# Silu of z in the state stage, a tile-by-tile way from scan output to statistics, and experts in other slots

### What is the reference?

```python
xn = layernorm(x)
u, z = split(rmsnorm(xn) @ in_proj_w + in_proj_b)          # 256 channels each
u = silu(causal_conv1d(u))                                  # 4 taps
dt = clip(softplus(...u...), 0.001, 0.1); b = tanh(u @ b_w); c = tanh(u @ c_w)
h[t] = exp(dt[t] * a) * h[t-1] + dt[t] * u[t] * b[t]        # for each of 16 states
y[t] = sum over states(h[t] * c[t]) + u[t] * d
r = xn + (y * silu(z)) @ out_proj_w + out_proj_b
x = x + layernorm(r)
xt = layernorm(x); logits = xt @ Wg                         # top 2 of 8, renormalised softmax
out = sum over experts(combine[e] * (relu(xt @ W1[e]) @ W2[e]))
x = x + layernorm(out)
```

### Which lines change?

Silu of z (`silu_z`, with its tanhs) moves from the scan of the second part into the state stage, where the middle part of c (`mid_c`) goes one state later. For each 128-token tile the transposed y and its projection lie in one PSUM bank of their own, three banks for the three tiles; gating, projection, the add of the residual and the statistics follow tile by tile, where one semaphore released a whole part before. In `WHEN`, the first part's pieces get earlier slots, the exponentials of the routing stand ahead of the fourth expert's relu, and the first expert of the second part stands ahead of the first part's last expert's output.

```diff
+        Y_TILES = [CHAIN, GB, GA[:, 0:T]]
...
-        def yT_of(j, h):
-
-            if H * SUB[j] <= T:
-                return CHAIN[:, h * SUB[j]:(h + 1) * SUB[j]]
-            return [CHAIN, GB][h][:, 0:SUB[j]]
+        def yT_of(t):
+
+            return Y_TILES[t][:, 0:inner]
+
+        def projected(t):
+
+            return Y_TILES[t][:, inner:inner + d_model]
...
+        EXPERTS_LAST = [17.02] + [17.4 + 0.2 * e for e in range(1, n_exp)]
         WHEN = {
-            "take_y": (0, 16.05), "transpose_y": (1, 16.2), "times_z": (1.5, 16.2), "project_out": (2, 16.4),
-            "add_x0": (3, 16.4), "rstd_r": (3.5, 16.4), "add_x": (4, 16.6), "look_y": (8, 16.65), "rstd_y": (8.5, 16.65),
-            "silu_z": (1, LAST + 1), "keep_clock": (3, 4), "complete": (17.15, 17.9),
-            "transpose_x1": (5, 16.58), "take_xn1T": (5, 16.58), "gate": (6.5, 16.7), "rank": (10, 17), "exp_logits": (12, 16.72),
-            "weigh": (13, 17.15),
-            "expert_in": list(zip((6, 7.5, 10.5, 13.5, 15.5, 16.25, 16.55, 16.75), (17.4 + 0.2 * e for e in range(n_exp)))),
-            "relu": list(zip((6, 7.5, 10.5, 13.5, 15.5, 16.25, 16.55, 16.75), (17.4 + 0.2 * e for e in range(n_exp)))),
-            "expert_out": list(zip((9, 12, 15, 16.05, 16.5, 16.6, 17.05, 17.2), (17.7 + 0.2 * e for e in range(n_exp)))),
-            "mix": list(zip((14.5, 16.1, 16.3, 16.5, 16.7, 17.1, 17.25, 17.3), (17.7 + 0.2 * e for e in range(n_exp)))),
+            "take_y": (-2, 16.05), "transpose_y": (1, 16.2), "times_z": (1.2, 16.2), "project_out": (2, 16.4),
+            "add_x0": (2.2, 16.4), "rstd_r": (3, 16.4), "add_x": (4.2, 16.6), "look_y": (7, 16.65), "rstd_y": (7.5, 16.65),
+            "keep_clock": (2.5, 3.5), "complete": (17.15, 17.9),
+            "transpose_x1": (4.5, 16.58), "take_xn1T": (4.5, 16.58), "gate": (5.5, 16.7), "rank": (9, 17), "exp_logits": (9.5, 16.72),
+            "weigh": (12, 17.15),
+            "expert_in": list(zip((5, 6.2, 8.8, 10.8, 13.2, 15.6, 16.25, 16.55), EXPERTS_LAST)),
+            "relu": list(zip((5, 6.2, 8.8, 10.8, 13.2, 15.6, 16.25, 16.55), EXPERTS_LAST)),
+            "expert_out": list(zip((7.6, 9.6, 12.2, 14.6, 16.05, 16.5, 16.6, 17.05), (17.7 + 0.2 * e for e in range(n_exp)))),
+            "mix": list(zip((14.5, 15.5, 16.1, 16.3, 16.5, 16.7, 17.1, 17.3), (17.7 + 0.2 * e for e in range(n_exp)))),
...
-                          (9, lambda: squares_dt(OWN, 0)), (9, lambda: squares_dt(OWN, 1)), (13, mid_c),
-                          (12, lambda: z_half(0)), (13, lambda: z_half(1))]
+                          (9, lambda: squares_dt(OWN, 0)), (9, lambda: squares_dt(OWN, 1)), (14, mid_c),
+                          (12, lambda: z_half(0)), (12, lambda: z_tanh(0)), (13, lambda: z_half(1)), (13, lambda: z_tanh(1))]
...
-            pieces += [(-15 + 2 * h, LAST + 1, lambda j, h=h: z_tanh(h)) for h in range(H)]
...
             def project_out(j):
-                pe.wait_ge(g_ready, j + 1)
                 for t in range(ST[j]):
+                    pe.wait_ge(g_ready, tiles_to(j) + t + 1)
                     for h in range(H):
-                        last = mm(tile(CHAIN, t), tile(g[j][:, h * SUB[j]:(h + 1) * SUB[j]], t), rest("wout", h * P, P),
+                        last = mm(projected(t), tile(g[j][:, h * SUB[j]:(h + 1) * SUB[j]], t), rest("wout", h * P, P),
                                   start=h == 0, stop=h == H - 1)
-                last.then_inc(proj_done, 1)
+                    last.then_inc(proj_done, 1)
...
-                          (10, lambda: dt_of(OWN, 0)), (10, lambda: dt_of(OWN, 1)), (13, dtu_own), (13, low_c)]
+                          (10, lambda: dt_of(OWN, 0)), (10, lambda: dt_of(OWN, 1)), (13, silu_z), (13, dtu_own), (13, low_c)]
...
             def times_z(j):
                 dve.wait_ge(zs2_ready, 1)
-                dve.wait_ge(yT_done, j + 1)
-                for h in range(H):
-                    last = ve.tensor_tensor(g[j][:, h * SUB[j]:(h + 1) * SUB[j]], yT_of(j, h), part(half(zs2, h), j), ALU.mult)
-                last.then_inc(g_ready, 1)
+                for t in range(ST[j]):
+                    dve.wait_ge(yT_done, tiles_to(j) + t + 1)
+                    ve.tensor_tensor(halves(g[j])[:, :, t * P:(t + 1) * P], halves(yT_of(t)),
+                                     halves(zs2[:, :])[:, :, AT[j] + t * P:AT[j] + (t + 1) * P], ALU.mult).then_inc(g_ready, 1)
 
             def add_x0(j):
-                dve.wait_ge(proj_done, j + 1)
                 dve.wait_ge(x0b_ready, 1)
-                ve.tensor_tensor(r[j][:, :], CHAIN[:, 0:SUB[j]], part(x0b, j), ALU.add).then_inc(r_ready, 1)
-                dve.wait_ge(r_ready, j + 1)
-                stats("r", j, ST[j], lambda t: tile(r[j], t))
+                for t in range(ST[j] + 1):
+                    if t < ST[j]:
+                        dve.wait_ge(proj_done, tiles_to(j) + t + 1)
+                        ve.tensor_tensor(tile(r[j], t), projected(t), tile(part(x0b, j), t), ALU.add).then_inc(r_ready, 1)
+                    if t:
+                        dve.wait_ge(r_ready, tiles_to(j) + t)
+                        last = ve.bn_stats(st["r"][j][:, 6 * (t - 1):6 * t], tile(r[j], t - 1))
+                last.then_inc(bn["r"], 1)
+                aggregate("r", j, ST[j])
...
-            pieces = [(*WHEN["silu_z"], lambda j: silu_z()), (*WHEN["times_z"], times_z), (*WHEN["add_x0"], add_x0), (*WHEN["add_x"], add_x),
+            pieces = [(*WHEN["times_z"], times_z), (*WHEN["add_x0"], add_x0), (*WHEN["add_x"], add_x),
```

More of the change, by code:

```diff
@@ L821, in transpose_y @@
                     for h in range(H):
-                        yT = transpose(tile(yT_of(j, h), t), ysb[j][:, t * inner + h * P:t * inner + (h + 1) * P])
-                yT.then_inc(yT_done, 1)
+                        yT = transpose(tile(yT_of(t), h), ysb[j][:, t * inner + h * P:t * inner + (h + 1) * P])
+                    yT.then_inc(yT_done, 1)
             def project_out(j):
-                pe.wait_ge(g_ready, j + 1)
                 for t in range(ST[j]):
+                    pe.wait_ge(g_ready, tiles_to(j) + t + 1)
                     for h in range(H):
-                        last = mm(tile(CHAIN, t), tile(g[j][:, h * SUB[j]:(h + 1) * SUB[j]], t), rest("wout", h * P, P),
+                        last = mm(projected(t), tile(g[j][:, h * SUB[j]:(h + 1) * SUB[j]], t), rest("wout", h * P, P),
                                   start=h == 0, stop=h == H - 1)
-                last.then_inc(proj_done, 1)
+                    last.then_inc(proj_done, 1)
             def transpose_x1(j):
@@ L901, in stats, with aggregate @@
                 last.then_inc(bn[kind], 1)
+                aggregate(kind, i, n)
+            def aggregate(kind, i, n):
                 dve.wait_ge(bn[kind], i + 1)
```

### Where does the old version spend its time?

How to read it: one execution, slowest core, us unless ns; L and a number is a source line. 1 busy time by engine, 2 the same in 40 slices (tenths; PEclk the granted TensorE clock), 3 DMA queues, 4 the chain that set the end, 5 groups by cost and what they waited for, 6 DMA issues and landing times.

```text
span 158.7 us, 2585 instructions; the slowest of 8 cores (158.0 to 158.7 us)
## 1 busy us (share of the span) xinstructions
PE 110.6 (70%) x476; PEld 68.8 (43%) x478; DVE 133.8 (84%) x307; ACT 91.5 (58%) x219; POOL 88.2 (56%) x89
## 2 busy tenths in 40 slices
PE   5989799954910310258677686967989879999970
PEld 2443333312200100045546364756558658778960
DVE  3688859999998996999999999997699973768742
ACT  3158455678999749765767546386048823333320
POOL 4329031799999979999967699900303000110462
PEclk9999999996555555555555555697899999999997
DMA  3810029999829943000000610000000000000001
GB/s 75 232 51 2 0 91 359 310 273 318 260 82 375 302 149 155 2 0 0 2 0 0 219 45 0 4 2 2 0 0 2 0 6 0 0 4 0 0 17 51
DMA packets 4027, 13.45 MB, mean 85 GB/s; under 512 B 374, under 2 KB 1926, under 8 KB 2988
## 3 DMA queue, kind: packets, MB, share of 16 engines
q1 hardware_dynamic: 4012, 13.29, 26.0%
HBM read 12.95 MB, written 0.34 MB: 84 GB/s over the span
## 4 chain that ended last, share of the span: by engine, by line
PE 37%; DVE 21%; issue 20%; ACT 14%; POOL 3%; DVEq 1%; ACTq 1%; POOLq 0%
PE Y L707 11%; PE HT L859 6%; DVE hc L1111 6%; PE G L871 5%; DVE hs L1098 4%; ACT Y L627 4%; PE CB L871 2%; PE HT L713 2%; PE Y L829 2%; PE HT L761 2%; PE Y L713 2%; DVE db L1081 2%; ACT CB L627 1%; POOL db L480 1%; ACT G L627 1%
## 5 line engine op out<-in xcount | busy, mean ns | idle before, releaser
L707 PE MATMUL Y<-fw,hc 128*128 128x128 f32 x128 | 28.4, 370 | 14.1 <-DVE hc L1111 14.1
L500 POOL TENSOR_TENSOR db<-dtu,b_bc 128x768 f32<-128x768 f32 x16 | 28.9, 1832 | 4.8 <-DVE hs L1098 3.5
L707 PEld LDWEIGHTS Y<-fw,hc 128*128 128x128 f32 x128 | 21.4, 194 | 23.4 <-issue 22.4
L480 POOL TENSOR_TENSOR db<-dtu,b_bc 128x1024 f32<-128x1024 f32 x8 | 18.9, 2362 | 1.3 <-DVE dtu L1043 0.9
L859 PE MATMUL HT<-xn1T,w_sb 128*128 128x384 f32 (+1 forms) x64 | 16.5, 383 | 0.0
L416 POOL TENSOR_SCALAR rs_r<-mv_r 128x3 f32<-128x3 f32 (+1 forms) x2 | 0.7, 344 | 25.7 <-DVE mv_r L904 25.7
L1098 DVE TENSOR_TENSOR_SCAN hs<-HT,db 128x770 f32<-128x770 f32 x8 | 14.0, 1754 | 0.0
L1098 DVE TENSOR_TENSOR_SCAN hs<-G,db 128x770 f32<-128x770 f32 x8 | 14.0, 1750 | 0.0
L477 POOL TENSOR_TENSOR db<-dtu,b_bc 128x512 f32<-128x512 f32 x8 | 10.5, 1314 | 6.0 <-DVE dtu L1040 6.0
L664 ACT ACTIVATE hT<-HT 128x384 f32<-128x384 f32 x16 | 7.7, 489 | 10.4 <-PE HT L859 10.3
L871 PE MATMUL G<-w_sb,hT 128*128 128x128 f32 x96 | 13.0, 279 | 0.4 <-ACT hT L660 0.4
(11 more groups left out here) (185 smaller groups left out, 262.3 us busy)
## 6 DMA issues: line engine op xcount, KB each, us to landing
b_bc<-b_rows SPq DMA_DIRECT2D x6, 1024.0 KB, 8.6
b_bc<-b_rows SPq DMA_DIRECT2D x4, 512.0 KB, 4.4
w_sb<-w SPq DMA_DIRECT2D x2, 1024.0 KB, 18.6
rw<-rest_w SPq DMA_DIRECT2D x1, 513.5 KB, 6.2
dtu<-c_rows SPq DMA_DIRECT2D x1, 512.0 KB, 3.9
u_own<-c_rows SPq DMA_DIRECT2D x1, 512.0 KB, 4.8
fw<-first_w SPq DMA_DIRECT2D x1, 327.0 KB, 3.9
xt<-x_before SPq DMA_DIRECT2D x1, 256.0 KB, 2.6
```

The costliest lines, as they stand in the source:

```text
L480: last = gp.tensor_tensor(halves(big(db, s)), halves(dtu[BEFORE][:, :]), b_bc[:, s * T:(s + 1) * T].unsqueeze(1).to_broadcast([P, H, T]), ...
L500: gp.tensor_tensor(halves(flat_db(n))[:, :, 1:], of_sub(dtu[OWN], j), part(b_bc[:, s * T:(s + 1) * T], j).unsqueeze(1).to_broadcast([P, H, ...
L707: return mm(dst, src, first("ident"), start=start, stop=stop, is_transpose=True)
```

### How long did it take before?

| what | value |
|---|---|
| time, median of 3 runs | 161.19 us (160.69 to 166.27) |
| time of the profiled execution | 160.44 us |
| its span, slowest core | 158.7 us (cores 158.0 to 158.7) |
| VectorE busy | 133.8 us (84%) |
| TensorE matmuls busy | 110.6 us (70%) |
| ScalarE busy | 91.5 us (58%) |
| GpSimd busy | 88.2 us (56%) |
| chain that ended last | TensorE 37%, VectorE 21%, issue 20%, ScalarE 14% |

### Did it help?

Change in run time: -2.9%.

The changed kernel took 156.26 us (median of 4, 156.21 to 156.70) against 161.28 us for the kernel before (median of 4, 160.69 to 166.27): a ratio of 0.9706, 95% interval 0.9672 to 0.9741, so 4.7 us (4.2 to 5.3 us) faster.

The account below looks back on a forecast made before the run. VectorE was taken to set the pace until near 131 us, TensorE from 133 to 147 us, then a chain of small steps. Terms 0.4 - 1.2 - 0.5 - 3.0 + 1.8 = -2.5 us gave 158.7 us, range 156.6 to 161.2 us.

Parts of the forecast that it names:

- the +1.8 us for the expert in the scan stretch: Scan stretch: one expert enters, with a mix of some 0.9 us, where TensorE has 2.3 us free; +1.8 us.
- the +0.4 us for Silu in the state stage: State stage, before the scans: taking in Silu of z and two tanhs on ScalarE was counted as +0.4 us.
- -1.2 us for Silu: Right behind the scan output: Silu of z, 1.22 us on VectorE, leaves this place; -1.2 us later.
- -0.5 us for the tiles: Scan output to residual, tile by tile: VectorE's projection wait mostly goes, smaller instructions give back about 0.4 us; net -0.5 us.
- the wait of 1.16 us: Scan output to residual: VectorE's wait for the projection, 1.16 us, which should mostly go with tiles.
- An expert was to take 3.0 us out of TensorE's stretch behind the scans: Stretch that TensorE bounds, 133 to 147 us: one expert leaves, 1.54 us in and 1.50 us out; -3.0 us.
- The strongest way to the other side: Scans: experts ahead of transposes that free VectorE's three product buffers stall them; Silu's 1.22 us paid in full; 161.8 us.

### Why was the prediction wrong?

The direction was right, the size was not: 2.5 us were forecast, 4.7 us measured, and 156.26 us lies below the range of 156.6 to 161.2 us. A gain of over 2% had been given a chance of 0.32, less than a time within 2%. The main cause of the outcome is that TensorE, with nearly the same work to do, stands less between the copy of the first part's scan output and VectorE's last instruction: 5.21 us where it had stood for 8.34 us, in a path that fell from 50.07 to 46.48 us. The new slots are the largest piece: put alone into the kernel before they shorten the path by 1.77 us, and with all old slots put back into the changed kernel it is 2.93 us longer. Of the 2.93 us, 1.03 us are lost already when only the slots of the first part's way to its experts are the old ones; the slots of routing and of the experts were not separated. The rest comes from tiles and Silu: with the new slots in, the tiles took 1.36 us off the path with Silu left in its old place and 1.81 us with Silu moved.

The steps that failed are two terms of the sum: the +1.8 us for the expert in the scan stretch, where 0.83 us were measured, and the +0.4 us for Silu in the state stage, where -0.28 us were measured. The two terms of the way from scan output to the first expert, -1.2 us for Silu and -0.5 us for the tiles, come to the -1.77 us that the way lost, but by luck: each was wrong in its size and its reason.

Term by term, on cores at the full granted clock:

- **The state stage was to pay 0.4 us for Silu; it became 0.28 us shorter.** This term had the wrong sign. From making dt to the first scan it took 12.53 us before and 12.25 us after, on every core. The 2.32 us that ScalarE stood and the 0.94 us that VectorE then waited were read rightly; that the added 1.15 us (Silu and dt times u took 1.73 + 1.21 us, dt times u alone 1.79 us) fits into VectorE's waits whole was not believed. These were more than the 0.94 us: VectorE stood for 1.32 us of this section before, 0.34 us of it ahead of an earlier product, and for 0.06 us after. Putting Silu, its tanhs and the middle part of c back brought the 12.53 us back. Whether Silu's place or the later place of the middle part of c brings the 0.28 us was not separated.
- **Silu was to give 1.2 us on the way; it gave nothing by itself.** The way by whole parts took 10.49 us with Silu in it and 10.45 us without: VectorE's 1.22 us lay beside the copy and the transposes of y, for which it would have waited 1.28 us. The small wait of 0.17 us behind Silu had hidden this. With tiles the move was worth 0.47 us on the way.
- **The tiles were to give 0.5 us; they gave 1.27 us on the way** (10.49 to 9.22 us, new slots, Silu in its old place). The basis was wrong too: the wait of 1.16 us that was read as their gain stands on the slowest core alone, whose clock had fallen during the projection. The other seven cores show the same instruction without a wait: when VectorE came to its slot, behind a scan, the projection was done. What had to go was that slot: with tiles, Silu moved and the old slots of the way it takes 9.67 us, with the new ones 8.75 us. With whole parts at the new slots a wait of 0.98 us for the projection does appear on a core at the full clock, and it is this one that the tiles take away.
- **An expert was to take 3.0 us out of TensorE's stretch behind the scans; from the copy of the second part's scan output to the end it became 2.66 us shorter** (23.48 to 20.82 us). This term was sized well.
- **The scan stretch was to grow by 1.8 us; it grew by 0.83 us** (16.08 to 16.91 us, from the first expert to the copy of the second part's scan output). The 2.3 us that TensorE had free there were named, but the 1.8 us came without a working: an expert's 3.0 us less these 2.3 us gives 0.7 us, near what was measured. TensorE was busy for 14.43 of 16.07 us before and 16.91 of 16.91 us after: the idle time was filled to the end. VectorE, which was to set the pace until the scans end, was busy for 14.91 us of it after, with one more mix, and did not come to set it.

The sum is -0.28 - 1.77 + 0.83 - 2.66 = -3.88 us, the way counted as one. The strongest way to the other side, experts that hold up the scans' product buffers, is not in the changed kernel's trace: between 105 and 132 us VectorE waited 0.94 us for transposes and at most 0.3 us for anything else, and by the profile never for TensorE to free a product buffer.

In the profiled executions the slowest cores' spans differ by 4.1 us: 3.88 us by this sum, and about 0.2 us in the first part's scan (medians of the cores). The times of all executions differ by 4.7 us (4.2 to 5.3). One core of the kernel before lost 1.1 us on the way to a fallen clock and became the slowest of its execution, though only 0.2 us above the next (158.7 against 158.5 us); none of the changed kernel's eight lost anything there in its profile. What such falls make of the times of the other executions was not measured, so some 0.6 us of the 4.7 us stay open.

### What carries over to other kernels?

Where an engine with fixed work bounds the end of a kernel, count its idle time in the stretch ahead of it: it tells about how much earlier slots for its work can bring. Here it was 1.64 us, filled whole, and the new slots alone made the path 1.77 us shorter. An instruction that stands ahead of a short wait may cost nothing: look at what the next instruction would have waited for without it, not at the instruction's length. Changes along one chain do not add: on the way to the first expert the tiles with Silu moved brought 0.62 us at the old slots (10.52 to 9.90 us) and 1.74 us at the new ones (10.49 to 8.75 us), the new slots brought nothing for whole parts, and moving Silu brought 0.04 us with whole parts and 0.47 us with tiles.

### What did the runs show of the hardware?

The clock differs from core to core in one execution. Twelve matmuls of the projection, in the kernel before, on the slowest core and on another, and VectorE's add behind them on the other; then the granted clock of the slowest core, microsecond by microsecond (stretch, length, busy time by engine, clock, DMA).

```profile
108.48 2.67 PE L829 MATMUL Y<-rw,gates 128*128 128x128 f32 x12 [1.09 <-DVE gates L1118]
```

```profile
109.34 1.58 PE L829 MATMUL Y<-rw,gates 128*128 128x128 f32 x12 [1.09 <-DVE gates L1118]
...
111.09 0.56 DVE L1124 TENSOR_TENSOR r<-Y,x0b 128x384 f32<-128x384 f32 x1
```

```profile
core 6: us, PE busy (x) PEld busy (x) DVE busy (x) ACT busy (x) POOL busy (x), PEclk, DMA share, GB/s
...
107.00:108.00 1.00, 0.39 (x4) 0.15 (x2) 0.83 (x3) 1.00 (x6) 0.00 (x0) 1.00 0.00 0
108.00:109.00 1.00, 0.52 (x3) 0.55 (x4) 1.00 (x3) 1.00 (x5) 0.00 (x0) 0.86 0.00 0
109.00:110.00 1.00, 1.00 (x7) 1.00 (x6) 1.00 (x3) 0.82 (x4) 0.00 (x0) 0.50 0.00 0
```

On seven cores the twelve matmuls took 1.57 or 1.58 us, on this one 2.67 us: its clock fell from 1.00 (2.4 GHz) to 0.50 (1.2 GHz) near 109 us, when TensorE had been busy for 0.39 us of one microsecond and 0.52 us of the next. Why it fell on this core alone was not tested: on the other core TensorE was busy for 0.38 and 0.53 us in the same two microseconds of its work, and its clock stayed at 1.00. A page of the slowest core shows what befell that core; a row that carries a sum should be looked up on a second one.

Two of VectorE's instructions took longer beside one of GpSimd's. In the changed kernel Silu took 1.73 us in the state stage, where it overlapped GpSimd's instruction for the remainder of c, and 1.22 us in the kernel before, where GpSimd had nothing to do; dt times u took 1.79 us beside the same GpSimd instruction before, as these lines show, and 1.21 us after, when it stood behind Silu:

```profile
57.22 1.16 POOL L462 TENSOR_TENSOR c_rest<-bcT,c 128x512 f32<-128x512 f32 x1
...
57.67 1.79 DVE L1047 TENSOR_TENSOR dtu<-dt,u_own 128x1024 f32<-128x1024 f32 x1
```

The Trainium skill, "SBUF — State Buffer", section "SBUF: two separate sides", says that VectorE and GpSimd share a pair of ports under an exclusive lock, held for a whole instruction, and that of VectorE's instructions those with two SBUF inputs meet it. The rows agree in kind: whichever of these two started while GpSimd's instruction ran was 0.5 to 0.6 us longer. So Silu took over a delay that dt times u had paid, and the pair grew by 1.15 us instead of Silu's 1.22 us.
